# Attention kernel: where single tiles of the value projection stand among the scores, and in how many pieces

## What was changed

One value tile that has a fill of its own no longer runs in two parts of three matmuls. All six stand behind the fourth score, and nothing stands between the third and the fourth. The single tiles are now tile 2 in slot 12 and tile 5 in slot 20; slots 6 and 22 take two tiles each, three terms and two channel tiles for each of them, one tile in each part.

```diff
-    (5, END, "mean", 0, LAST), (6, END, "v", (0, 1), NEXT), (8, END, "qk", 0, NEXT),
-    (9, END, "rowsum", 0, CUR), (10, END, "qk", 1, NEXT), (12, END, "v", (1, 2), NEXT),
+    (5, END, "mean", 0, LAST), (6, END, "v", (0, 2), NEXT), (8, END, "qk", 0, NEXT),
+    (9, END, "rowsum", 0, CUR), (10, END, "qk", 1, NEXT), (12, END, "v", (2, 1), NEXT),
...
-    (17, END, "rowsum", 1, CUR), (18, END, "v", (3, 2), NEXT), (20, END, "v", (5, 2), NEXT),
-    (21, MID, "maxrow", 3, CUR), (22, END, "v", (7, 1), NEXT), (24, END, "qk", 4, NEXT),
+    (17, END, "rowsum", 1, CUR), (18, END, "v", (3, 2), NEXT), (20, END, "v", (5, 1), NEXT),
+    (21, MID, "maxrow", 3, CUR), (22, END, "v", (6, 2), NEXT), (24, END, "qk", 4, NEXT),
...
+                if kind == "v" and i[1] == 1:
+                    if part == 0:
+                        return
+                    part = 0
+                    whole = True
+                else:
+                    whole = False
...
-                    first, count = i
-                    kt, place = (first + part, part) if count == 2 else (first, 0)
-                    for t in range(CT) if count == 2 else (part,):
+                    kt, place = i[0] + part, part
+                    for t in range(CT):
...
-                if part == 1 or kind not in IN_PARTS:
+                if part == 1 or whole or kind not in IN_PARTS:
                     ins.then_inc(x_filled, 1)
```

## The computation

```python
qkv = jnp.einsum('balc,adc->bald', xa, W_in) + b_in[None, :, None, :]
q, k, v = jnp.split(qkv, 3, axis=-1)          # 8 heads of 32 channels
scores = jnp.einsum('balhd,bamhd->bahlm', q * scale, k)
attn = jax.nn.softmax(scores, axis=-1)
o = jnp.einsum('bahlm,bamhd->balhd', attn, v).reshape(b, A, L, c)
o = jnp.einsum('balc,adc->bald', o, W_out) + b_out[None, :, None, :]
y = o + xa                                     # then a layer norm over c
```

## The kernel as it stood

| | |
|---|---|
| median time, us | 4172.23 |
| profiled execution, us | 4170.19 |
| its span, us | 4168.4 |
| PE / POOL / DVE / ACT busy | 98% / 92% / 79% / 65% |
| mean granted clock | 0.991 |
| chain that ended last | PE 95%, ACT 3%, DVE 2% |
| exponential of 128x512, mean | 0.598 us |
| two of them back to back behind ready scores (slot 13) | 1.08 us |
| copy of one value tile, 128x256 (after slot 6) | 0.38 us |

### Its profile

One profiled execution on the slowest core, in us unless ns is written; L12 is line 12 of the kernel. 1 busy time (PEld: TensorE's weight loads), 2 busy tenths in 40 slices (PEclk: granted clock), 3 DMA queues, 4 the chain that ended last, 5 costly groups with the idle time before them and its releaser, 6 DMA issues.

```text
span 4168.4 us, 62442 instructions
## 1 busy us (share of the span) xinstructions
PE 4102.8 (98%) x23200; PEld 2378.8 (57%) x23200; DVE 3305.4 (79%) x3333; ACT 2710.9 (65%) x4868; POOL 3842.7 (92%) x1865
## 2 busy tenths in 40 slices
PE   8999999999999999999999999999999999999996
PEld 5555555555555555555555555555555555555552
DVE  6777887887888788878878887888888788778874
ACT  4666666666666666666666666666666666666664
POOL 4999999999999999999999999999999999999996
PEclk8999999999999999999999999999999999999998
DMA  5323334333344233343332433333432324333321
GB/s 170 82 72 72 78 91 102 84 73 88 81 102 97 72 72 82 87 102 92 82 77 75 102 97 76 69 86 83 117 92 69 79 71 101 97 79 73 79 72 46
DMA packets 173198, 356.57 MB, mean 86 GB/s; under 512 B 32992, under 2 KB 72032, under 8 KB 172896
## 3 DMA queue, kind: packets, MB, share of 16 engines
q1 hardware_dynamic: 172896, 352.58, 34.6%
HBM read 77.21 MB, written 38.27 MB: 28 GB/s over the span
## 4 chain that ended last, share of the span: by engine, by line
PE 95%; ACT 3%; DVE 2%; issue 0%; DMA 0%; SPq 0%; POOLq 0%; ACTq 0%; POOL 0%; DVEq 0%
PE ps_s L674 25%; PE ps_o L702 23%; PE ps_m L689 22%; PE ps_x L767 8%; PE ps_x L748 5%; PE ps_x L778 3%; PE ps_x L726 3%; PE ps_x L732 3%; ACT probs L523 2%; PE ps_x L756 1%; DVE parts L560 1%; ACT parts L468 1%; DVE y L627 1%; PE ps_x L783 0%; DVE row_neg L643 0%
## 5 line engine op out<-in xcount | busy, mean ns | idle before, releaser
L523 ACT ACTIVATE probs<-ps_s 128x512 f32<-128x512 f32 x4096 | 2288.2, 598 | 1293.0 <-PE ps_s L674 1290.1
L446 POOL TENSOR_TENSOR sums<-sums,probs 128x1024 f32<-128x1024 f32 x1280 | 3040.7, 2415 | 46.3 <-ACT probs L523 42.8
L643 DVE TENSOR_REDUCE row_neg<-ps_m 128x1 f32<-128x1024 f32 x2048 | 2437.0, 1212 | 648.6 <-PE ps_m L689 645.3
L674 PE MATMUL ps_s<-q_stack,k_stack 98*128 98x512 f32 x4096 | 1571.0, 441 | 18.5 <-ACT probs L523 10.8
L674 PEld LDWEIGHTS ps_s<-q_stack,k_stack 98*128 98x128 f32 x4096 | 733.1, 188 | 718.9 <-issue 330.2
L689 PE MATMUL ps_m<-k_stack,q_stack 96*128 96x512 f32 x4096 | 1133.2, 398 | 2.8 <-DVE row_neg L643 2.8
L702 PE MATMUL ps_o<-probs,v 128*32 128x512 f32 x8192 | 990.3, 601 | 0.0
L446 POOL TENSOR_TENSOR sums<-probs 128x512 f32<-128x512 f32 x512 | 736.9, 1470 | 239.9 <-ACT probs L523 239.7
L689 PEld LDWEIGHTS ps_m<-k_stack,q_stack 96*128 96x128 f32 x4096 | 768.5, 190 | 188.1 <-DVE row_neg L643 32.1
L702 PEld LDWEIGHTS ps_o<-probs,v 128*32 128x32 f32 x8192 | 214.4, 109 | 450.6 <-issue 409.1
L748 PE MATMUL ps_x<-attn,wo 128*128 128x512 f32 x500 | 253.6, 598 | 0.8 <-DVE attn L595 0.8
(11 more groups left out here) (102 smaller groups left out, 2076.7 us busy)
## 6 DMA issues: line engine op xcount, KB each, us to landing
q_stack<-parts SPq DMA_DIRECT2D x256, 256.0 KB, 4.1
k_stack<-parts SPq DMA_DIRECT2D x256, 256.0 KB, 4.4
scratch<-in_x SPq DMA_DIRECT2D x32, 1024.0 KB, 5.0
q_stack<-parts SPq DMA_DIRECT2D x256, 128.0 KB, 4.4
k_stack<-parts SPq DMA_DIRECT2D x256, 128.0 KB, 4.0
y<-in_x SPq DMA_DIRECT2D x32, 1024.0 KB, 5.1
scratch<-stat_q SPq DMA_DIRECT2D x256, 128.0 KB, 2.7
out_y<-y SPq DMA_DIRECT2D x32, 1024.0 KB, 4.0
```

What stands on the lines that cost most here:

```text
L446: pool.tensor_tensor(acc, first, probs[:, u % PRING, cols], ALU.add).then_inc(summed, 1)
L523: act.activation(probs[:, u % PRING, j * HALF:(j + 1) * HALF], ps_s[:, j % 2, :], ACT.Exp, scale=SCALE).then_inc(exp_done, 1)
L643: dve.tensor_reduce(row_neg[:, step % 2, c:c + 1], ps_m[:, c % 2, :], mybir.AxisListType.X, ALU.max, negate=True).then_inc(chunk_maxed, 1)
L674: pe.matmul(ps_s[:, j % 2, :], k_stack[0:ROWS, s // 2, j, t * P:(t + 1) * P], q_stack[0:ROWS, s // 2, s % 2, j, :], start=True, stop=True) ...
```

## Expected

TensorE was taken to bound the kernel, so only its small waits could change. 2 x 0.12 + 2 x 0.18 = 0.60 us a turn, times 31 turns, 18.6 us, gave 4153.6, taken as 4155; range 4147 to 4168 us.

## On the chip

Change in run time: -0.22%.

The changed kernel takes 4163.82 us (median of 16 runs, 4160.53 to 4166.91), the kernel before 4172.61 us beside it (16 runs). The ratio is 0.9978, with a 95% interval of 0.9971 to 0.9985: 8.8 us faster, about 0.2%. The forecast time was 4155.

The account below looks back on a forecast made before the run.

Parts of the forecast that it names:

- TensorE bounds the kernel: Whole kernel: TensorE is busy 98% of the span and 95% of the chain; only its small waits in touched slots can change.
- A single tile in two parts: Slots with one value tile: 0.36 us is lost; the fourth score directly behind the third returns about 0.12, 0.24 stays.
- The two-tile copy in front of the exponentials: Behind slots 12 and 20: the 0.60 us copy holds up exponentials, losing 0.18; a single tile's 0.38 copy should remove this.
- Slots 6 and 22 take two tiles at no cost: Slots 6 and 22: the two-tile copy comes behind the second exponential, where ScalarE has room; twelve value matmuls cover the exponentials.
- the second term of the sum: Wait behind the two-tile copies of slots 12 and 20, expected to go: 2 x 0.18 us a turn.
- The sum: One turn: 2 x 0.12 + 2 x 0.18 = 0.60 us gained; times 31 turns, 18.6 us.
- The strongest way to slower: Slots 13 and 21: early copy stands fully in the exponential chain (0.38), one-piece fill returns nothing; +0.40 a turn, about 4185 us.
- the rival: Slot 27, follow-up experiments: VectorE is late through its own work order or transfers, the longer rescale a companion; no chance given.

## Review

### Why the prediction came out as it did, and where half of the gain went

The main cause of the 8.8 us gained is that ScalarE holds TensorE up less around the single value tiles: 0.47 us a turn in slots 6, 7, 12, 13 and 20 to 23. About twice as much was forecast. The main reason why it is not more is that 0.19 of the 0.47 us come back in slot 27, where VectorE is late with a row maximum; a smaller one is that 0.60 us were forecast for the touched slots. VectorE is late because its first rescale (a multiplication of 128x1024 elements with both inputs in SBUF, done in slot 25 for the layer norm) has waited for GpSimd's running sum of the probabilities.

**TensorE bounds the kernel, so only its small waits in the touched slots can change.** The first half is right: it was busy 98% of the span before and 99% after. The second half is wrong: slot 27, which the change doesn't touch, grew from 3.92 to 4.11 us, since TensorE waits there for VectorE.

**A single tile in two parts loses 0.36 us; one piece gives 0.12 of it back.** Right in kind, a little large. With all six matmuls of a single tile behind the fourth score, and the tiles placed as before, slots 6 and 7 became 0.102 shorter and slots 22 and 23 0.103. In the changed kernel the two exponentials take 1.09 where they took 1.20, and the second score of the next slot still waits 0.28.

**The two-tile copy in front of the exponentials loses 0.18 us behind slots 12 and 20, a one-tile copy none.** This held: with the single tiles moved to slots 12 and 20 but still in two parts, the third and fourth scores of slot 13 took 0.46 instead of 0.65 us. Slots 12 and 13 became 0.54 us shorter. The prediction's terms give the same: 0.72 off for six matmuls and 0.18 off for this wait, with 0.36 added for the single tile that now stands there.

**Slots 6 and 22 take two tiles at no cost.** Not quite, and here the second term of the sum was mis-sized. Six more matmuls are 0.72 us, and the single tile's loss of 0.36 should have gone, so each of these slots and its follower should have grown by 0.36 together. In the kernel with only the tiles moved they grew by 0.42, so the move gave 0.23 us a turn, and not 0.36. Half of the difference is seen in the chain of slot 6: from the third score to the maxima's matmuls it takes 2.41 us after the change (1991.21 to 1993.62), where 2.38 would be free of waits. Where the other half stands isn't shown. Slots 18 and 19, which held two tiles all along, take the same 7.25 us as these do now.

**The sum, 0.60 us a turn, 18.6 us.** This is the step that failed. The two terms measured 0.47 together, and a third, +0.19 in slot 27, was missing; the other 23 slots added 0.05. The net is 0.23 us a turn in the profiled runs, 6.8 us over the 30 inner turns. The forecast left 1.4 us for small waits elsewhere; slot 27 alone took 5.7. The range, 4147 to 4168, held the time because it was wide on that side.

**The strongest way to slower: the early copy of the single tile stands in the chain of exponentials.** It did not happen: the copy of one tile (0.38 us) ran from 2015.89 and the next exponential from 2016.17, and slot 13's later scores did not wait.

**What was missing.** GpSimd is 92% busy, and nothing in the chain names it. But its adds keep their length when TensorE's slots get shorter. With slots 17 to 23 shorter by 0.23 us, its last add before slot 24 ended 0.22 later against the start of that slot, the rescale of y on VectorE took 1.44 instead of 1.22, and slot 27 went from 3.92 to 4.11. Making that one add half as wide (half of its columns left out of the sum) brought the rescale back to 1.22 and slot 27 to 3.89, and the turn from 126.91 to 126.67 us. The kernel took 4157.6 us then, beside 4170.3 for the kernel before. Putting a 0.39 us add in front of it in the kernel before raised the rescale to 1.58 and slot 27 to 4.27. So the tie between GpSimd's add and slot 27 is shown in both directions; the rival, a lateness of VectorE's own, is out.

Why the rescale waits is seen from its end: in five kernels it ends 1.08 to 1.09 us after GpSimd's add. The Trainium skill, page "SBUF — State Buffer", section "Who interferes with whom", says that a VectorE instruction with two SBUF inputs contends with a GpSimd instruction that reads SBUF, and that the later one is blocked until the first has finished. The traces agree: the wait moved one for one with the end of the add. They agree the other way round too: GpSimd's next group of four adds begins while the rescale still runs, 0.20 us ahead of its end before, 0.40 after and 0.17 with the short add, and took 6.07, 6.26 and 6.04 us. The wait needn't end with the add that runs when VectorE's instruction starts: in one turn of the kernel with the 0.39 us add another two-input instruction of VectorE waited for three adds in a row and took 7.05 us instead of 2.2, and that turn was 6.2 us longer than most.

### What to carry to other kernels

When waits of a few tenths are taken out of the bounding engine, look for what does not get shorter with it. An engine at 92%, off the chain, then lags more against the same work, and if another engine shares something with it, the lag appears there. In the records such a blocked instruction is not an idle gap but a longer instruction, so compare the lengths of the same instruction by its place in the loop, not its mean; lengths of each slot, averaged over turns, found in one table what a view of the waits had spread over many rows. Look at the spread over the turns beside the mean: with the extra add a mean of +0.19 us in slot 4 was one turn with 5.7 us, and 29 with nothing.

### What the runs showed of the hardware

- A blocked instruction of VectorE with two inputs in SBUF shows as busy: the same multiplication of 128x1024 is recorded as 1.22, 1.44, 1.58 or 1.87 us, by how long GpSimd's add in front of it still runs. The second rescale of each turn, which falls among adds of GpSimd that follow each other at once, took 1.86 to 1.88 on average in each of the six kernels.
- Among such adds VectorE mostly gets its turn behind one of them, but not always: the subtraction that makes x_lo, 2.20 or 2.21 us in the same place of the other inner turns, took 7.05 once and ended 1.09 us behind the third add.
- Two exponentials of 128x512 whose scores are both ready take 1.08 to 1.09 us; if the second score comes only as the first exponential ends, 1.19 to 1.20. Whether three value matmuls stood between the third and fourth scores or behind both thus changed ScalarE's time by 0.1 us, with the same instructions.
- In a loop whose order is fixed the slots' lengths repeat from turn to turn: the standard deviation is at most 0.02 us in the kernels before and after, and 0.03 in slot 27 with the one-piece fill alone. Between the profiled runs of the kernel before and of the one with the extra add, the slots but 4, 5 and 27 agree to 0.015 us. So a difference of 0.05 us in one slot can be read from one profiled run, although the whole time moves by several us between runs.
